# An attention-like block and a codebook layer on one core: tiles 0 and 1 together over the arriving context, and the first weights built in tiles 3 to 6

## The chip, the cores and the metric

The kernel runs on one core of a Trainium2 chip. The metric is the device time of the whole program in microseconds, as the median of several runs. A core has TensorE (matrix multiply, results in the eight PSUM banks), VectorE, ScalarE, GpSimd and SyncE, which only issues transfers here. Each engine works through its own list in order; semaphores tie the lists together. In the profile they are PE, DVE, ACT, POOL and SP, and the names of the tools in the code are `nc.vector`, `nc.scalar` and so on.

## The reference

Cut to what matters:

```python
x = x + fake_quant(layernorm(x)) @ fake_quant(ctx)        # x: 2 x 1024 x 2048, ctx: 2 x 2048 x 2048
h = layernorm(x)
# cw = rows of codebooks (32 x 128 x 64) picked by centroids (32 x 32); W = rows picked by codes (32 x 2048)
dots = h @ cw.T                                           # 32 scores of a token
dots = (dots - mean(dots)) * rsqrt(var(dots) + 1e-5) * ln_weight
m = softmax(dots) > 0.5
y = (h @ W.T + bias) * (any(m over scores) & repeat(any(m over tokens), 64))
out = x + y
```

`fake_quant` rounds to 256 steps; the kernel keeps codes of 8 bits and multiplies them as whole numbers.

## The kernel before

The 2048 tokens are 16 tiles of 128; tiles 0 to 7 belong to the first batch and its context, 8 to 15 to the second. There are two phases.

**Main phase, tiles 0 to 15.** For each tile: `bn1` (L1299, VectorE) takes the statistics of x, GpSimd's `ln1` (L814) makes scale and offset, `quantise` (L864, ScalarE) writes q1 as bytes, `turn_q1` (L1064, TensorE) transposes it in eight pieces, `drain_q1T` (L874, ScalarE) copies it out. Then come 64 matmuls of 512 columns (`product`, L1099, shown as L1101) into banks 0 to 3, one sum of 16 matmuls a bank. `residual` (L1324, VectorE) adds x to each sum and takes the statistics of the result x1. `ln2`, `normalise` (L879) give x2; `turn_x2` (L1074) transposes it in four groups into banks 5 and 6, `drain_hi` (L885, ScalarE) and `drain_lo` (L1341, VectorE) split it in two halves of 16 bits, and `score` (L1084) makes the 32 scores into bank 7, kept by `keep_score`. The work on x2 of a tile is placed between the matmuls of the next one, at places (sum, k) fixed in the code (`USUAL` and `LATE`, L1104).

**The context.** It is loaded as eight k of two halves, 1.05 MB each, into four stage buffers (`load_ctx`, L572). `quantise_ctx` (L1310, VectorE, shown as L1321) makes bytes of it (c8), and `widen` (L893 on ScalarE, L901; L1353 on VectorE, L1358) makes 16-bit values (q2). Of the first context VectorE widens only k=7. The second context is quantised by VectorE during tiles 0 to 6, two halves a tile, through two stage buffers, and widened in tiles 7 and 8 as those release the first.

**The first weights.** `w0` holds 16 pieces of the codebook layer's first weights. VectorE finds the absolute maximum of the codebooks (L1376), TensorE and VectorE reduce it over the partitions (L1164 to L1378), and scaled high and low codebooks follow (L1391, L1393). A piece is built as a one-hot of the codes (L1410) times the codebooks: four matmuls of 512 columns (`build`, L1153, shown as L1158), drained by ScalarE (L917) or VectorE (L1415). All 16 pieces are built between the parts of tile 0, three in a k (`CHUNKS`, L300). The score weights `cw` (64 small matmuls, L1176) are made before tile 0.

**Order.** SyncE loads x of tile 0, five small scalars, codes, centroids and codebooks, stores codes and centroids as bytes and loads them back, and loads context parts between and behind (L582 to L606). `tile_by_pairs` (L1134) runs tile 0 over k as the parts arrive; tile 1 begins after it. Tiles 2 to 5 are a loop on TensorE, and others on the other engines.

**Last phase.** After tile 15, 112 steps of 24 matmuls (L1270) multiply x2 by the weights, with more weights built between (L1241). The change doesn't touch their work.

## Time and profile before

| | us |
|---|---|
| median of 3 runs (lowest, highest) | 979.32 (978.76, 981.11) |
| profiled execution, its own time | 982.69 |
| its span, first to last instruction | 980.9 |
| TensorE busy | 917.5 (94%) |
| VectorE busy | 657.4 (67%) |
| ScalarE busy | 336.1 (34%) |
| GpSimd busy | 54.4 (6%) |
| mean granted clock of TensorE | 0.989 |

The page divides the span into 40 slices; TensorE's busy tenths are 0, 6, 6, 8 in the first four and 9 from the fifth on, its clock is below 9 tenths only in the third. A line of a group gives the source line, the engine, what is written and read with shapes, the count, busy time and mean duration, and the idle time before with what ended it. A granted clock of 1.00 is 2.4 GHz, 0.5 is 1.2 GHz. Busy times of neighbouring matmuls overlap, since they are pipelined; the distance between their starts is the price of one.

### The profile page before, as it was taken

What the parts mean: (1) busy time and instruction counts of PE and PEld (TensorE: products, weight loads), DVE (VectorE), ACT (ScalarE), POOL (GpSimd) and SP (SyncE); (2) the same over time, 40 slices, a digit from 0 to 9 for tenths busy, and PEclk for the clock granted to TensorE, in tenths of its full rate; (3) what the DMA queues carried; (4) which work ended last, traced back from release to release, by engine and by line L of the source; (5) the groups of instructions that cost most, each with busy time, mean ns of one, the idle gap of its engine ahead of it and who ended that gap; (6) DMA issues with size and microseconds to landing.
All of it is one profiled execution on the core that took longest, in us unless ns stands there. A gap on an engine that the chain in (4) does not pass through costs nothing.

```text
span 980.9 us, 13305 instructions
## 1 busy us (share of the span) xinstructions
PE 917.5 (94%) x5011; PEld 423.5 (43%) x5011; DVE 657.4 (67%) x1038; ACT 336.1 (34%) x416; POOL 54.4 (6%) x158
## 2 busy tenths in 40 slices
PE   0668999999999999999999999999999999999998
PEld 0213555444444454444444444444444444444443
DVE  5788877788767437387888656656648476584733
ACT  2883454486545322223232233331123121221200
POOL 0021110121111010000000000000000000000000
PEclk9989999999999999999999999999999999999999
DMA  7997987836998967588775675253644536445232
GB/s 227 412 343 280 312 311 266 304 137 212 295 276 256 275 237 230 176 241 226 207 208 188 193 250 171 87 182 107 205 151 139 172 89 204 145 157 178 86 109 74
DMA packets 97403, 203.95 MB, mean 208 GB/s; under 512 B 37280, under 2 KB 38560, under 8 KB 92960
## 3 DMA queue, kind: packets, MB, share of 16 engines
q1 hardware_dynamic: 97344, 203.15, 64.4%
q8 instruction: 38, 0.62, 0.2%
q14 instruction: 21, 0.17, 0.1%
HBM read 136.99 MB, written 58.79 MB: 200 GB/s over the span
## 4 chain that ended last, share of the span: by engine, by line
PE 71%; DMA 11%; DVE 10%; issue 4%; ACT 2%; SPq 1%; POOL 1%; DVEq 0%; ACTq 0%; POOLq 0%
PE ps L1270 56%; PE ps L1101 9%; DMA r_ctx<-in_ctx 7%; PE ps L1241 4%; DVE r_big L1321 3%; DVE r_mid L1331 1%; DMA r_mid<-in_ctx 1%; ACT r_q1T L877 1%; DVE r_mid L1343 1%; DMA r_x<-in_L_ffn_codebooks 1%; DVE r_q1T L1549 1%; DVE r_big L1561 1%; DVE stats L1334 1%; DMA r_x<-in_x 1%; DMA r_ctx<-x2T_spill 0%
## 5 line engine op out<-in xcount | busy, mean ns | idle before, releaser
L1101 PE MATMUL ps<-r_big,r_q1T 128*128 128x512 f16 x1024 | 240.6, 390 | 5.9 <-DVE r_mid L1331 2.5
L1270 PE MATMUL ps<-r_big,r_ctx 128*128 128x512 f16 x768 | 169.4, 379 | 0.0
L1101 PEld LDWEIGHTS ps<-r_big,r_q1T 128*128 128x128 f16 x1024 | 99.4, 100 | 127.7 <-issue 16.1
L1270 PEld LDWEIGHTS ps<-r_big,r_ctx 128*128 128x128 f16 x768 | 73.5, 98 | 94.2 <-issue 8.2
L1270 PE MATMUL ps<-r_big,r_x 128*128 128x512 f16 x480 | 104.9, 379 | 0.8 <-issue 0.8
L1270 PE MATMUL ps<-r_big 128*128 128x512 f16 x480 | 104.9, 379 | 0.0
L1270 PE MATMUL ps<-w,r_ctx 128*128 128x512 f16 x384 | 84.5, 379 | 0.2 <-DMA r_ctx<-x2T_spill 0.2
L1021 ACT ACTIVATE r_q1T<-ps 128x512 f32<-128x512 f32 x32 | 18.9, 592 | 170.2 <-PE ps L1270 170.2
L1270 PEld LDWEIGHTS ps<-r_big,r_x 128*128 128x128 f16 x480 | 46.8, 98 | 57.7 <-ACT ps L1004 1.2
L1270 PEld LDWEIGHTS ps<-r_big 128*128 128x128 f16 x480 | 47.0, 98 | 56.6
L1028 ACT ACTIVATE r_big<-ps 128x512 f16<-128x512 f32 x72 | 37.6, 600 | 77.1 <-PE ps L1241 77.1
L1331 DVE SCALAR_TENSOR_TENSOR r_mid<-ps,sv,r_x 128x512 f32<-128x512 f32 x56 | 41.6, 742 | 24.8 <-PE ps L1101 13.0
L883 ACT ACTIVATE r_x<-r_mid,ab 128x2048 f32<-128x2048 f32 x16 | 33.5, 2094 | 70.1 <-POOL ab L838 70.1
L1270 PEld LDWEIGHTS ps<-w,r_ctx 128*128 128x128 f16 x384 | 37.0, 98 | 45.5 <-issue 2.3
L1645 DVE TENSOR_TENSOR r_x<-ps,r_ctx 128x512 f32<-128x512 f32 x16 | 11.0, 688 | 64.1 <-PE ps L1270 64.1
L1304 DVE BATCH_NORM_STATS2 stats<-r_x 128x6 f32<-128x512 f32 x56 | 35.0, 674 | 24.5 <-DMA r_x<-in_x 24.4
L1561 DVE TENSOR_TENSOR r_big<-ps,r_big 128x512 f16<-128x512 f32 x72 | 49.1, 683 | 0.0
L1021 ACT ACTIVATE r_x<-ps 128x512 f32<-128x512 f32 x32 | 19.0, 599 | 85.4 <-PE ps L1270 75.0
L1334 DVE BATCH_NORM_STATS2 stats<-r_mid 128x6 f32<-128x512 f32 x64 | 44.4, 694 | 2.2
L901 ACT ACTIVATE r_big<-r_big,sv 128x2048 f16<-128x2048 uint8 x22 | 43.0, 1994 | 2.9 <-DVE r_big L1321 2.9
L877 ACT ACTIVATE r_q1T<-ps,sv 128x2048 f16<-128x2048 uint8 x16 | 31.5, 1966 | 33.5 <-PE ps L1071 33.5
L1270 PE MATMUL ps<-w,r_x 128*128 128x512 f16 x192 | 42.1, 379 | 0.0
(167 smaller groups left out, 1089.6 us busy)
## 6 DMA issues: line engine op xcount, KB each, us to landing
r_ctx<-in_ctx SPq DMA_DIRECT2D x24, 1024.0 KB, 9.0
r_ctx<-x2T_spill SPq DMA_DIRECT2D x48, 512.0 KB, 4.4
x_spill<-r_mid SPq DMA_DIRECT2D x32, 512.0 KB, 4.6
r_x<-in_x SPq DMA_DIRECT2D x28, 512.0 KB, 5.5
x2T_spill<-r_mid SPq DMA_DIRECT2D x12, 1024.0 KB, 6.2
r_ctx<-x_spill SPq DMA_DIRECT2D x48, 256.0 KB, 3.9
out<-r_ctx SPq DMA_DIRECT2D x48, 256.0 KB, 3.7
r_mid<-codes_u SPq DMA_DIRECT2D x34, 256.0 KB, 5.4
```

The lines of the kernel that those rows point to most:

```text
L877: nc.scalar.activation(q1T[t.odd], ps[:, 4, :].bitcast(U8), ACT.Identity, bias=nz1).then_inc(q1T_ready, 1)
L883: nc.scalar.activation(x2, x1, ACT.Identity, bias=ab2[:, 2:3], scale=ab2[:, 0:1]).then_inc(x2_ready, 1)
L901: nc.scalar.activation(q2[:, k, :, cols], c8[:, k, :, cols], ACT.Identity, bias=nz2).then_inc(q2_act, 1)
L1021: nc.scalar.activation(dst, ps[:, bank(n), :], ACT.Copy, scale=-1.0 if name == "P4" else 1.0).then_inc(y_copied, 1)
L1028: nc.scalar.activation(W[link.to][:, link.k, 0, :], ps[:, link.bank, :], ACT.Copy).then_inc(w_hi, 1)
L1101: return pe.matmul(ps[:, n, :], lhs[:, k, :, e], q2[:, k, e, n * NB:(n + 1) * NB], start=(k == 0 and e == 0), stop=(k == KP - 1 and e == 1))
L1241: mm = pe.matmul(ps[e * SUB:(e + 1) * SUB, link.bank, :], cb[:, 2 * link.books + e, :], hot[link.u % 4][:, e * NB:(e + 1) * NB], start=(li ...
L1270: mm = pe.matmul(ps[:, bank(n), :], x[k][:, v, :], w[:, k, u, :], start=(name == "P4" and k == 0 and i == 0), stop=(k == 7 and i == 2), sk ...
L1304: bn = nc.vector.bn_stats(stats1[:, n, :], xt[x_at(t)][:, n * NB:(n + 1) * NB])
L1331: nc.vector.scalar_tensor_tensor(x1[:, cols], ps[:, n, :], ss, xt[x_at(t)][:, cols], ALU.mult, ALU.add).then_inc(x1_written, 1)
L1334: bn = nc.vector.bn_stats(stats2[:, n, :], x1[:, cols])
L1561: nc.vector.tensor_tensor(w[:, link.k, 1, :], ps[:, link.bank, :], w[:, link.k, 0, :], ALU.subtract).then_inc(w_lo, 1)
```

## The change

- TensorE runs tiles 0 and 1 together: `part_of` does 8 matmuls of one tile for one k; tile 1 has banks 4 to 7. Tile 1's sums are added in place over its x.
- SyncE issues context parts right behind x of tile 0, with x of tiles 1 and 2 and the codes and codebooks among them. The four scalars go by ScalarE's queue, and the layer norm's weights have a semaphore of their own.
- VectorE also widens the second half of k = 3 to 6 of the first context. ScalarE quantises the first half of each k of the second context.
- The maximum over partitions is made by GpSimd. `cw` is made in the middle of tile 2; piece 0 of w0 in tile 3, and five pieces in each of tiles 4, 5 and 6, all through banks 5 and 6 and drained by ScalarE. The codes for them are loaded in four parts.
- w0's room serves as x slot of tile 2, codebooks, codes, centroid one-hots and tile 1's transposed x2 until then. In the last phase two buffers in r_x swap places.
- Tiles 2 to 7 are written out instead of looped; turns, scores and sums have other places in them.

```diff
...
-        xt = [r_x[:, 0:D], r_x[:, D:2 * D], r_big[:, KP * 2 * N + 6 * D:KP * 2 * N + 8 * D].bitcast(F32)]
+        w0_room = w0[:, :, :, :].rearrange("p w v n -> p (w v n)")
+        xt = [r_x[:, 0:D], r_x[:, D:2 * D], w0_room[:, 0:2 * D].bitcast(F32),
+              r_big[:, KP * 2 * N + 6 * D:KP * 2 * N + 8 * D].bitcast(F32)]
...
+        cb32 = w0_room[:, 2 * D:4 * D].bitcast(F32)
...
+        def main_bank(t, n):
+            return n + 4 if isinstance(t.t, int) and t.t == 1 else n
+        def q_bank(t):
+            return {0: 4, 1: 5, 2: 0}.get(t.t, 4) if isinstance(t.t, int) else 4
+        def builds(t):
+            return {3: range(0, 1), 4: range(1, 6), 5: range(6, 11), 6: range(11, 16)}.get(t, range(0))
...
-            return h == 0 if b else k == KP - 1
+            return h == 0 if b else k == KP - 1 or (h == 1 and k >= 3)
+        def c8_by_act(b, k, h):
+            return b == 1 and h == 0
...
                 sp.dma_start(stage[i], ctx_v[b][k, h]).then_inc(ctx_loaded[i], 16)
             load_x(Tile(0), 0)
             load_x(Tile(0), 1)
-            for c, src in ((s1_c, s1), (s2_c, s2), (z1_c, z1), (z2_c, z2), (lnw_b[:, :], lnw)):
-                sp.dma_start(c, src.partition_broadcast(P)).then_inc(consts_loaded, 16)
+            load_ctx(0, 0, 0)
+            load_ctx(0, 0, 1)
+            load_x(Tile(1), 0)
+            load_x(Tile(1), 1)
+            load_ctx(0, 1, 0)
+            load_ctx(0, 1, 1)
+            sp.dma_start(lnw_b[:, :], lnw.partition_broadcast(P)).then_inc(lnw_loaded, 16)
             sp.dma_start(codes32, codes).then_inc(codes_loaded, 16)
             sp.dma_start(cent32, centroids).then_inc(cent_loaded, 16)
+            load_ctx(0, 2, 0)
+            load_ctx(0, 2, 1)
             sp.dma_start(cb32, codebooks.rearrange("c j s -> j c s")).then_inc(cb_loaded, 16)
+            load_ctx(0, 3, 0)
+            load_ctx(0, 3, 1)
...
-            load_ctx(0, 0, 0)
-            load_ctx(0, 0, 1)
+            load_ctx(0, 4, 0)
+            load_ctx(0, 4, 1)
+            load_x(Tile(2), 0)
+            load_x(Tile(2), 1)
+            load_ctx(0, 5, 0)
+            load_ctx(0, 5, 1)
...
-            for k in range(1, KP):
+            for k in (6, 7):
                 load_ctx(0, k, 0)
                 load_ctx(0, k, 1)
...
+            load_ctx(1, 0, 0)
+            load_ctx(1, 0, 1)
+            def load_codes0(g):
+                wait(sp, hot0_ready, 4 * g - 4)
...
+                sp.dma_start(codes0[g % 2], codes_dram[0, 8 * g:8 * g + 8, :].rearrange("c n -> (c n)")
+                             .partition_broadcast(P)).then_inc(codes0_loaded, 16)
...
+            for h in range(2):
+                sp.wait_ge(x1_written, 2 * h + 2)
+                load_x(Tile(3), h)
+                store_x1(Tile(0), h)
+            load_ctx(1, 1, 0)
+            load_ctx(1, 1, 1)
+            for h in range(2):
+                sp.wait_ge(x1_written, 4 + 2 * h + 2)
+                store_x1(Tile(1), h)
+            sp.wait_ge(codes_stored, 16)
+            load_codes0(0)
+            load_codes0(1)
+            sp.wait_ge(x1_written, 8 + 2)
+            store_x1(Tile(2), 0)
+            load_ctx(1, 2, 0)
+            load_ctx(1, 2, 1)
+            store_xT(Tile(0), 0)
+            sp.wait_ge(x1_of_1_stored, 32)
+            sp.wait_ge(x2_ready, 2)
+            load_x(Tile(4), 0)
+            load_x(Tile(4), 1)
+            sp.wait_ge(x1_written, 8 + 4)
+            store_x1(Tile(2), 1)
+            store_xT(Tile(1), 0)
+            tile(Tile(3), more_ctx=True)
+            load_codes0(2)
+            tile(Tile(4), more_ctx=True)
+            load_codes0(3)
+            tile(Tile(5), more_ctx=True)
+            tile(Tile(6), more_ctx=True)
+            tile(Tile(7), more_ctx=True, at_once=True)
...
             ln1(Tile(1))
+            pool.wait_ge(w_abs, 1)
+            nc.gpsimd.partition_all_reduce(wmax, wpow[:, 0:1], P, bass.bass_isa.ReduceOp.max).then_inc(w_all, 1)
+            ln1(Tile(2))
             ln2(Tile(0))
-            walk(pool, tile, 1, 6)
-            tile(Tile(7))
-            tile(Tile(8))
+            ln2(Tile(1))
+            ln1(Tile(3))
+            ln2(Tile(2))
+            for t in range(3, 9):
+                tile(Tile(t))
...
+            def quantise_ctx(k):
+                i, n = stage_of(1, k, 0)
+                act.wait_ge(ctx_loaded[i], n * 16)
+                q2_wait(act, 0, k, 0)
...
+                nc.scalar.activation(c8[:, k, :, 0:N // 2], stage[i], ACT.Identity, bias=z2_c,
+                                     scale=rs[:, 1:2]).then_inc(c8_act, 1)
+            def drain_w0(w):
+                act.wait_ge(w0_built, w + 1)
...
+                nc.scalar.activation(w0[:, w, :, :], w_ps, ACT.Copy).then_inc(w0_drained, 1)
...
+            for c, src in ((s1_c, s1), (s2_c, s2), (z1_c, z1), (z2_c, z2)):
+                act.dma_start(c, src.partition_broadcast(P)).then_inc(consts_loaded, 16)
...
-            for k in range(KP):
+            for k in range(KP - 1):
                 for h in range(2):
                     if not q2_by_dve(0, k, h):
                         widen(0, k, h)
...
+                if k == 0:
+                    quantise(Tile(1))
+                if k == 1:
+                    drain_q1T(Tile(1))
                 if k == 5:
-                    quantise(Tile(1))
...
+                    quantise(Tile(2))
+            drain_q1T(Tile(2))
+            quantise_ctx(0)
+            normalise(Tile(0))
             act.wait_ge(cw_done, 1)
-            drain_q1T(Tile(1))
+            nc.scalar.activation(cw[:, :, :], cw_ps, ACT.Copy).then_inc(cw_ready, 1)
+            quantise(Tile(3))
+            drain_hi(Tile(0), 0)
+            drain_hi(Tile(0), 1)
+            quantise_ctx(1)
+            drain_q1T(Tile(3))
+            drain_hi(Tile(0), 2)
+            drain_hi(Tile(0), 3)
+            normalise(Tile(1))
+            quantise_ctx(2)
+            for g in range(G):
+                drain_hi(Tile(1), g)
...
+                ws = builds(t.t) if isinstance(t.t, int) else ()
+                if isinstance(t.t, int) and 3 < t.t < TB:
+                    quantise_ctx(t.t - 1)
+                for w in ws[:2] if len(ws) > 1 else ():
+                    drain_w0(w)
                 normalise(before)
+                for w in ws[2:3]:
+                    drain_w0(w)
                 drain_hi(before, 0)
                 drain_hi(before, 1)
                 if not last:
                     quantise(Tile(t.t + 1, t.half + t.odd, 1 - t.odd))
                 drain_hi(before, 2)
                 drain_hi(before, 3)
...
+            for t in range(3, 7):
+                tile(Tile(t))
+            quantise_ctx(6)
...
             normalise(Tile(6))
             widen(1, *mine[0])
             drain_hi(Tile(6), 0)
             drain_hi(Tile(6), 1)
+            quantise(Tile(8))
             widen(1, *mine[1])
-            quantise(Tile(8))
+            quantise_ctx(7)
             widen(1, *mine[2])
...
+            def part_of(t, k):
+                for n in range(4):
+                    if n % 2 == 0:
+                        q2_wait(pe, 0, k, n // 2)
+                    for e in range(2):
+                        mm = product(t, k, e, n)
+                    if k == KP - 1:
+                        mm.then_inc(main_done, 1)
+                    if (t.t, k, n) == (1, KP - 2, 3):
+                        pe.wait_ge(x1_written, 1)
+                        turn_q1(Tile(2))
...
+            def build_w0(w, turned):
+                pe.wait_ge(hot0_ready, w + 1)
+                pe.wait_ge(lo_ready, 4 * turned)
+                wait(pe, w0_drained, w)
+                build(w, w, w_ps, hot0[w % 2], w0_built)
...
+            pe.wait_ge(q1T_ready, 1)
+            part_of(Tile(0), 0)
+            part_of(Tile(0), 1)
+            turn_q1(Tile(1))
+            pe.wait_ge(q1T_ready, 2)
+            part_of(Tile(1), 0)
+            part_of(Tile(1), 1)
+            for k in range(2, KP - 2):
+                part_of(Tile(0), k)
+                part_of(Tile(1), k)
+            part_of(Tile(0), KP - 2)
+            part_of(Tile(0), KP - 1)
+            part_of(Tile(1), KP - 2)
+            part_of(Tile(1), KP - 1)
...
+            def between_2(n, k):
+                if (n, k) == (2, 2):
+                    build_cw()
+                if (n, k) == (3, 0):
                     pe.wait_ge(cw_ready, 1)
...
+                    turn_pair(Tile(0), 0)
+                if (n, k) == (3, 4):
+                    turn_pair(Tile(0), 2)
+                if (n, k) == (3, 2):
+                    turn_q1(Tile(3))
+            tile_between(Tile(2), between_2)
+            def between_3(n, k):
+                if (n, k) == (0, 4):
+                    pe.wait_ge(x1_written, 8)
+                    score(Tile(0))
+                if (n, k) == (0, 6):
+                    turn_pair(Tile(1), 0)
+                if (n, k) == (1, 6):
+                    turn_pair(Tile(1), 2)
+                if (n, k) == (2, 3):
+                    pe.wait_ge(score_kept, 1)
+                    score(Tile(1))
+                if (n, k) == (2, 4):
+                    turn_pair(Tile(2), 0)
+                if (n, k) == (3, 1):
+                    turn_pair(Tile(2), 2)
+                if (n, k) == (3, 3):
+                    turn_q1(Tile(4))
+                if (n, k) == (3, 7):
+                    build_w0(0, 3)
+            tile_between(Tile(3), between_3)
...
+                def between(n, k):
+                    if (t.t, n, k) == (4, 0, 4):
+                        pe.wait_ge(score_kept, 2)
+                        score(Tile(2))
+                    if (n, k) in ((0, 2), (0, 6), (1, 2)):
+                        build_w0(ws[((0, 2), (0, 6), (1, 2)).index((n, k))], t.t - 1)
+                    if (n, k) == (1, 6):
+                        pe.wait_ge(w0_drained, ws[2] + 1)
+                        turn_pair(Tile(t.t - 1), 0)
+                    if (n, k) == (2, 5):
+                        turn_pair(Tile(t.t - 1), 2)
+                    if (n, k) == (3, 3):
+                        build_w0(ws[3], t.t)
+                    if (n, k) == (3, 4):
+                        turn_q1(Tile(t.t + 1))
+                    if (n, k) == (3, 6):
+                        build_w0(ws[4], t.t)
+                    if (n, k) == (3, 7):
+                        score(Tile(t.t - 1))
+                tile_between(t, between)
...
             for k in range(KP):
...
+                quantise_ctx(0, k, 0)
+                quantise_ctx(0, k, 1)
+                if k < KP - 1 and q2_by_dve(0, k, 1):
+                    widen(0, k, 1)
+                if k == 0:
+                    bn1(Tile(1))
+                if k == 2:
+                    dve.wait_ge(codes_loaded, 16)
+                    nc.vector.tensor_copy(codes8, codes32).then_inc(codes8_ready, 1)
+                    dve.wait_ge(cent_loaded, 16)
+                    nc.vector.tensor_copy(cent8, cent32).then_inc(cent8_ready, 1)
+                if k == 3:
+                    dve.wait_ge(cb_loaded, 16)
+                    nc.vector.tensor_reduce(wpow[:, 0:1], cb32, AX.X, ALU.max, apply_absolute_value=True).then_inc(w_abs, 1)
                 if k == 4:
-                    bn1(Tile(1))
+                    bn1(Tile(2))
+                if k == 5:
+                    scale_weights()
+                if k == 6:
+                    low_weights()
             widen(0, 7, 0)
             widen(0, 7, 1)
             dve.wait_ge(c8_ready, 2 * KP)
-            quantise_ctx(1, 0, 0)
+            for n in range(4):
+                residual(Tile(0), n)
             quantise_ctx(1, 0, 1)
             for n in range(4):
-                residual(Tile(0), n)
-            quantise_ctx(1, 1, 0)
+                residual(Tile(1), n)
+            bn1(Tile(3))
+            residual(Tile(2), 0)
             quantise_ctx(1, 1, 1)
-            def tile(t, more_ctx=False, last=False):
+            residual(Tile(2), 1)
+            drain_lo(Tile(0), 0)
+            drain_lo(Tile(0), 1)
+            residual(Tile(2), 2)
+            drain_lo(Tile(0), 2)
+            drain_lo(Tile(0), 3)
+            residual(Tile(2), 3)
...
```

## Rows read from the trace of the kernel before

**Rows 1.** The windows view of the whole span: stretch, its length, busy us (count) by engine, PEclk, DMA share, GB/s

```profile
0.00:100.80 100.80, 55.49 (x332) 23.10 (x332) 75.33 (x100) 56.70 (x40) 11.65 (x31) 0.93 0.88 314
100.80:188.26 87.46, 86.12 (x599) 45.81 (x599) 67.58 (x120) 41.08 (x35) 12.18 (x45) 1.00 0.84 297
188.26:229.48 41.22, 36.86 (x250) 19.21 (x246) 30.82 (x52) 31.03 (x22) 10.39 (x18) 0.96 0.48 171
```

**Rows 2.** Waits of TensorE from 0 to 101 us: total us, times, longest

```profile
PE ps L1164 <- DVE wpow L1376: 17.1, 1, 17.1
PE ps L1158 <- DVE r_x L1410: 7.7, 5, 4.1
```

**Rows 3.** Timeline of TensorE from 22 to 75 us: start, busy us, line, operation, idle before

```profile
40.46 1.90 PE L1101 MATMUL ps<-r_big,r_q1T 128*128 128x512 f16 x8
46.98 3.46 PE L1101 MATMUL ps<-r_big,r_q1T 128*128 128x512 f16 x8
63.70 0.41 PE L1158 MATMUL ps<-r_x,cbh 128*64 128x512 f16 x2 [4.10 <-DVE r_x L1410]
```

**Rows 4.** Timeline of TensorE from 45 to 245 us

```profile
107.45 1.09 PE L1080 MATMUL ps<-id,r_x 128*128 128x128 f32 x8
116.61 0.63 PE L1094 MATMUL ps<-cw,r_mid 128*128 128x64 f16 x16
117.48 7.07 PE L1101 MATMUL ps<-r_big,r_q1T 128*128 128x512 f16 x32
204.57 1.03 PE L1071 MATMUL ps<-id,q 128*128 128x128 f16 x8 [1.63 <-ACT q L871]
229.48 12.25 PE L1101 MATMUL ps<-r_big,r_q1T 128*128 128x512 f16 x56
```

**Rows 5.** Groups of VectorE instructions by shape, 0 to 230 us: busy us, mean ns, idle before

```profile
L1304 DVE BATCH_NORM_STATS2 stats<-r_x 128x6 f32<-128x512 f32 x40 | 25.3, 678 | 24.5 <-DMA r_x<-in_x 24.4
L1331 DVE SCALAR_TENSOR_TENSOR r_mid<-ps,sv,r_x 128x512 f32<-128x512 f32 x34 | 25.1, 739 | 1.0 <-DMA x_spill<-r_mid 1.0
L1334 DVE BATCH_NORM_STATS2 stats<-r_mid 128x6 f32<-128x512 f32 x33 | 22.9, 694 | 1.1
L1321 DVE TENSOR_SCALAR r_big<-r_ctx,sv 128x2048 uint8<-128x2048 f32 x16 | 21.1, 1337 | 3.3 <-DMA r_ctx<-in_ctx 3.3
L1358 DVE TENSOR_SCALAR r_big<-r_big,sv 128x2048 f16<-128x2048 uint8 x10 | 12.2, 1262 | 0.0
L1393 DVE SCALAR_TENSOR_TENSOR cbl<-r_x,sv,cbh 128x2048 f16<-128x2048 f32 x1 | 2.4, 2350 | 0.0
L1376 DVE TENSOR_REDUCE wpow<-r_x 128x1 f32<-128x2048 f32 x1 | 2.3, 2285 | 2.5 <-DMA r_x<-in_L_ffn_codebooks 2.5
```

**Rows 6.** Groups of ScalarE instructions by shape, 0 to 230 us

```profile
L901 ACT ACTIVATE r_big<-r_big,sv 128x2048 f16<-128x2048 uint8 x22 | 43.0, 1994 | 2.9 <-DVE r_big L1321 2.9
L871 ACT ACTIVATE q<-r_x,sv 128x2048 uint8<-128x2048 f32 x10 | 20.9, 2093 | 18.1 <-POOL sv L826 18.1
L877 ACT ACTIVATE r_q1T<-ps,sv 128x2048 f16<-128x2048 uint8 x10 | 19.7, 1966 | 11.0 <-PE ps L1071 11.0
L890 ACT ACTIVATE r_mid<-ps 128x512 f16<-128x512 f32 x32 | 17.2, 587 | 4.8 <-PE ps L1080 4.8
L917 ACT ACTIVATE w<-ps 128x1024 f16<-128x1024 f32 x12 | 11.9, 1015 | 1.1 <-PE ps L1158 1.0
```

**Rows 7.** The DMA view from 13 to 62 us, in 40 equal slices

```profile
GB/s 173 129 214 371 398 334 273 298 395 428 428 381 398 418 418 421 415 411 405 405 411 418 398 411 421 398 411 418 401 411 418 398 415 405 264 244 374 361 395 324
```

**Rows 8.** GpSimd's instructions of line 807, then its timeline

```profile
L807 POOLq MODIFY_POOL_CONFIG  x2: 11/11/11, 1.1 to 1.2; - x2
...
12.82 0.14 POOL L807 IOTA sv<- 128x1 f32 x1 [11.71 <-issue]
13.21 0.18 POOL L817 TENSOR_TENSOR sv<-sv 128x1 f32<-128x1 f32 x1
61.85 1.83 POOL L819 TENSOR_TENSOR sv<-sv 128x1 f32<-128x1 f32 x1
```

394 lines of the change are left out of this document (215 added, 179 removed).

## The prediction

> **What bounds the kernel now.** I read the windows first. TensorE is busy 55.49 of the first 100.8 us at a granted clock of 0.93, 86.12 of the next 87.46, and 36.86 of the 41.22 up to 229.48, where tile 9 begins [rows 1, 4]. From there on its work and order don't change, so I ask one thing: when does tile 9 start. The waits name the early loss: 17.1 us for the maximum of the codebooks (L1376), then 7.7 us in five pieces for the one-hots of w0 (L1410) [rows 2]. Meanwhile the context comes in at about 410 GB/s from some 25 us on, but not before: the first slices hold 129 to 398 [rows 7]. So in the first stage TensorE is starved by the order of the loads, and after 100.8 it is nearly full: a matmul of 512 columns costs (7.07 - 1.90) / (32 - 8) = 0.215 us at full clock [rows 3, 4]. Tile 9 starts earlier only if idle time is filled and the work pushed back stays gapless.
>
> **1. Arrival: where tile 2 starts.** Before, it starts at 100.8 [rows 1]. Loads up to the last half of context 0: three x tiles of 1.05 MB, 16 halves of 1.05 MB, codes and codebooks 1.3 MB, 21.3 MB in all. At 410 GB/s from about 2.3 us that is 54 us. The codebooks come in short pieces; I add 3 us: 57. The four stage buffers make VectorE the closer limit. From the first half of k=3 (11.7 MB, 31 us) it has, with the groups' means [rows 5]: k=3 two quantisings 2.7, one widening 1.3, the absolute maximum 2.3; k=4 2.7 + 1.3 + statistics of tile 2 2.7; k=5 2.7 + 1.3 + scale and high codebooks about 2.2; k=6 2.7 + 1.3 + 2.35 + one-hot 0.7; k=7 2.7 + two widenings 2.5. Sum 31.4, with 1 for waits on halves: 31 + 32.4 = 63.4. ScalarE widens 16 - 6 = 10 halves (2.0 each), with two quantisings of x (2.1), two drains of q1T (2.0) in front of it [rows 6]: from 20 to about 56 us, under the cover of VectorE. TensorE has 16 parts of 8 matmuls, 1.7 us each. It waits at tile 0's k=7 until 63.4, then does 4 matmuls, tile 1's k=6, the turn of tile 2's q1 and tile 1's k=7: 0.9 + 1.7 + 0.5 + 1.7; the drain of q1T (2.0) overlaps the last, so tile 2 could start at 68.5. But it will have idled some 5 us by then: 4.10 idle before 63.70 was followed by slow matmuls, and one group of 8 took 3.46 where another took 1.90 [rows 3]. 1.2 GHz for the eight or so matmuls of the last parts adds 1.6. Tile 2 at 70, **-30.8 us**. Bounds 66 (VectorE's extras all fit into gaps) and 76 (all 24 at the low clock, and 3 us late data).
>
> **2. What is pushed behind it.** 16 builds of four matmuls, 64 x 0.215 = 13.8; the centroid weights, 64 small matmuls at the score's 0.87 / 32 = 0.027, 1.7; tile 0's turns, 2 x 1.0; its score 0.87 (117.48 - 116.61) [rows 4]. **+18.4**; all of it ran in idle time before. Bounds 15 (turns and score fall into gaps that stand anyway) and 22 (a fifth of it at the low clock).
>
> **3. Gaps from tile 2 to tile 9.** Content per tile: 64 x 0.215 = 13.8, turns 2.0, q1 0.5 (half of the slow 1.03), score 0.87 [rows 4]. Before: seven tiles, 14.0 of turns, 3.5, 6.1: 120.2 of 128.7, so 8.5 us of gaps. After, I walked the in-order lists of each engine:
> - Tile 2: score weights need banks 5 and 6 from tile 1's third sum, ready in time. Tile 3's q1 comes late, behind eight residuals and bn1 on VectorE (a residual with its statistics 1.43) [rows 5]. 1.4.
> - Tile 3: ScalarE's quantise_ctx(2) stands ahead of tile 1's drains and waits for a load issued only after tile 2's second sum and quantise_ctx(1). Two turns wait for drains, and the second pair of tile 2 waits for two residuals in front of drain_lo. 3.6.
> - Tiles 4 to 6: five builds each. w_ps is one buffer, so a build waits for the drain (1.0 [rows 6]) of the one before. Eight matmuls lie between builds, 1.7 us, and ScalarE's queue has the drains in the right order. ScalarE's load is about 15 us and VectorE's 16 us of a 21 us tile. 1.0 in all.
> - Tile 7: before, ScalarE quantised q1 of tile 8 late and TensorE waited 1.63 for it [rows 4]. Now one more 2 us quantise_ctx(7) and one more widening lie between that quantising and the drain of q1T: bn1(8) ends at about +8.4 of tile 7 (its x load is issued only when tile 6's last sum is read), GpSimd takes 3.7 beside VectorE's widenings (one step alone took 1.83 [rows 8]), and then ScalarE 2.1 + 2.0 + 2.0 + 2.0 + 1.2 + 2.0 = 11.3 [rows 6] ends at +23. TensorE could be through at +16.3. 6.8.
> - Tile 8: it starts after that idle time at the low clock, eight to ten matmuls at double price, 2.0.
> Sum 14.8, against 8.5: **+6.3**. The sum over 1 to 3: -30.8 + 18.4 + 6.3 = **-6.1**, tile 9 at 223.4. Bounds of part 3: no gap at all (-14.8) and a doubling of them (+14.8).
>
> **4. Small edits.** Scalars on ScalarE's queue: they gate the first quantising on VectorE; now they land behind at most two loads instead of behind lnw, 2 us earlier, covered since the data itself comes at 7 to 10 us. ScalarE's start is gated by GpSimd's 12.82 [rows 8], which stays. Loops written out, x slots, sum and score places: the same instructions; 0, with bounds of 1 us either way for instruction fetch. c8's first halves moved to ScalarE: 8 x 1.34 off VectorE, 8 x 2.1 on ScalarE [rows 5, 6], counted in 3. The softmax's wait on lnw: loaded 300 us before.
>
> **Two rules weighed.** GpSimd sat idle 11.71 us between the pool configuration at 1.1 and its iota at 12.82 [rows 8]. The new maximum over partitions comes after another such configuration, in mid-arrival. Its input is ready at about 38.7; with the row's 11.7 it ends at 50.4, and scaling is due at 49.6: 0.8, inside the 1 us for waits. The Trainium skill (GPSIMD Engine Reference, 2.1 Instruction dispatch) says that the first call into freshly loaded code pays a load of about 6 us that no instruction shows; by that, an estimate, it ends at 44.7 and costs nothing. The trace has about twice that.
>
> The slices hold 398 to 421 GB/s for most of the arrival [rows 7]. The Trainium skill (DMA: Bandwidth & Descriptors, Where 436 GB/s comes from) says that loads from HBM are bound near 358 GB/s for one core. By that, an estimate, the last half lands at 65 us, tile 2 starts 4 us later, and the sum is -2.1. The trace disagrees with it.
>
> **Rivals.**
> - A, the forecast: -6.1.
> - B, the pushed work stays gapless. Tile 4 to 6 in my walk show that it can, and VectorE's load falls by a half context per tile. If only tile 2's, 3's and 8's small gaps stay (half of 14.8), tile 9 is at 216: -13.5, so 966. Against it: the chain in tile 7 is plain in the queue's order.
> - C, the moved work is not hidden. Each of tiles 4 to 6 waits once per build for ScalarE: 15 x 0.4 = +6, profiled time about 982.6, no change. For it: TensorE's waits for w drains, of which the earlier stage had some; against it: 1.7 us between builds against 1.0 for a drain.
> - D, slower. After the cross-partition maximum GpSimd needs the standard code again, and pays 11.71 a second time. ln1 of tile 2 then starts at about 50.4 + 11.7 = 62 instead of 45; with GpSimd's slow steps (6 us, 1.83 for one [rows 8]) ScalarE quantises tile 2 at 68 to 70 and only then widens the first half of k=6 (in order), ready at 72. Tile 0's k=6, k=7 and tile 1's follow: 7.4 us, at the low clock more; tile 2 at 81. That is +11 on A, +5 in all: 984. It decides when the widening comes later than VectorE's 63.4. Against it: after the iota GpSimd ran ordinary operations at once, at 13.21 [rows 8], and the trace shows no second configuration there.
>
> **Numbers.** Chances: A 0.47, B 0.25, C 0.15, D 0.13. The profiled execution took 982.69 us, span 980.9; its time less 6.1 is 976.6. The median shown is 979.32, 3.4 below the profiled one, and the saving comes off it as well: 979.3 - 6.1 = 973.2, rounded to 973. A's own range is 968 to 978. For 8 in 10 I reach to B's middle and beyond it a little, 962, since a gapless walk would give 958, and up to 981, between C and D. About 0.3% (2.9 us) is what a measurement can tell from no change. Faster by more: most of A (0.42), B (0.25) and a little of C: 0.71. Within it: 0.05 of A and most of C: 0.16. Slower: D: 0.13.
>
> **What would show it.** Tile 2's first matmul near 70 (part 1); the last widening of k=7 on VectorE near 63; TensorE idle some 5 us before it and at a granted clock of half in the slice after. From tile 2 to tile 9 about 153 us where there were 128.7; a wait of 5 to 7 us of the first matmul of tile 8 for the drain of q1T; about 5 us of waits in tiles 2 and 3 on drain_lo and ScalarE; none over 1 us in tiles 4 to 6. GpSimd's step between ln1 of tiles 1 and 2 without 12 us after it. After tile 9 the same 751.5 us within 1. I'm wrong if tile 2 starts before 64 or after 76, if tile 7 has no wait for q1T (then B), or if tile 9 to the end changes by over 2 us.

## The result, and the profile after

The changed kernel takes 980.64 us (median of 20, 977.57 to 984.64), the kernel before, timed beside it, 978.12 us (20 runs, 975.80 to 981.89). The ratio is 1.0024, 95% interval 1.0015 to 1.0034: a small loss, about 2.4 us, where 973 and a gain of 6.1 us were forecast. The median lies at the very edge of the stated range (962 to 981), and the change goes the other way; the one rival that was slower, D, had a chance of 0.13. The profiled execution took 979.73 us, its span is 977.9 us at a granted clock of 0.990.

The windows view of the kernel after, cut at the starts of tile 2 and tile 9 (stretch, its length, busy us (count) by engine, PEclk, DMA share, GB/s), answers [rows 1]:

```profile
0.00:76.10 76.10, 38.67 (x152) 15.10 (x153) 50.49 (x65) 32.85 (x19) 13.10 (x28) 0.91 0.89 316
76.10:188.26 112.16, 104.08 (x793) 52.85 (x794) 84.41 (x153) 75.07 (x64) 20.75 (x51) 1.00 0.84 299
188.26:227.16 38.90, 32.53 (x225) 17.29 (x224) 28.21 (x44) 33.02 (x23) 9.86 (x17) 0.96 0.51 181
```

Tile 2 starts at 76.10 us (100.80 before, 70 forecast) and tile 9 at 227.16 (229.48 before, 223.4 forecast). So 24.7 us were won ahead of tile 2 and 22.4 of them given back by tile 9: 151.06 us for seven tiles that took 128.68. In the mean of the two profiles that each kernel has (the second ones follow below) 22.3 were won and 22.9 given back. ScalarE is busy 75.07 + 33.02 = 108.1 us of these 151.1; in [rows 1] it was 72.1 of 128.7.

TensorE's waits of the kernel after up to 235 us (total us, times, longest) answer [rows 2]:

```profile
PE ps L1213 <- ACT q L964: 20.6, 3, 18.3
PE ps L1243 <- ACT r_big L992: 14.2, 6, 4.0
PE ps L1243 <- ACT r_q1T L970: 6.9, 3, 4.5
PE ps L1222 <- DVE r_mid L1583: 4.1, 3, 2.8
PE ps L1243 <- DVE r_big L1598: 2.5, 3, 1.5
```

The 17.1 us for the codebooks' maximum and the 7.7 us for one-hots are gone. What stands there now is the start (18.3 us until the first quantised tile) and the wait for each widened piece of context.

Its DMA view from 13 to 62 us, in 40 slices of 1.2 us, answers [rows 7]:

```profile
GB/s 425 421 421 411 405 411 336 147 195 361 408 405 381 243 217 216 213 364 375 391 381 386 421 421 421 411 381 421 425 401 418 403 268 316 401 415 421 421 418 415
```

There are two holes in the full rate: 336, 147 and 195 GB/s at 20 to 24 us and four of 213 to 243 at 29 to 34 us. A smaller dip, 268 and 316 at 52 to 55 us, was not traced to a load. Ahead of the view, from 0 to 13 us, the windows view has 228 GB/s. SyncE's order of issue, in the timeline of its queue (start, us, line, transfer, count), names them:

```profile
8.83 1.77 SPq L628 DMA_DIRECT2D w<-in_L_ffn_codes  x1
...
16.72 0.75 SPq L632 DMA_DIRECT2D w<-in_L_ffn_codebooks  x1
20.82 11.58 SPq L617 DMA_DIRECT2D r_mid<-in_ctx  x2
```

The codes (256 KB, into 32 partitions) and the codebooks (1 MB, in pieces of 256 bytes) stand ahead of k = 3. The last line also shows SyncE held up behind them: issuing the two halves of k = 3 took it 11.58 us. VectorE's timeline shows what that costs its list (start, us, line, operation, idle before):

```profile
31.05 1.21 DVE L1655 CAST w<-w 32x2048 uint8<-32x2048 int32 x1
...
37.15 1.35 DVE L1558 TENSOR_SCALAR r_big<-r_mid,sv 128x2048 uint8<-128x2048 f32 x1 [4.80 <-DMA r_mid<-in_ctx]
...
68.30 2.47 DVE L1598 TENSOR_SCALAR r_big<-r_big,sv 128x2048 f16<-128x2048 uint8 x2
```

The first half of k = 3 is quantised from 37.15 where 31 was forecast, and the last widening ends at 70.8 where 63.4 was. The list in between is 33.6 us long; 32.4 was forecast.

TensorE's timeline at the marks that the forecast named answers [rows 4]:

```profile
76.10 4.06 PE L1243 MATMUL ps<-r_big,r_q1T 128*128 128x512 f16 x18 [0.33 <-ACT r_q1T L970]
...
113.65 1.26 PE L1222 MATMUL ps<-id,r_x 128*128 128x128 f32 x8 [2.80 <-DVE r_mid L1583]
...
198.37 0.62 PE L1213 MATMUL ps<-id,q 128*128 128x128 f16 x8 [1.48 <-ACT q L964]
...
206.95 8.77 PE L1243 MATMUL ps<-r_big,r_q1T 128*128 128x512 f16 x32 [4.51 <-ACT r_q1T L970]
...
227.16 1.02 PE L1243 MATMUL ps<-r_big,r_q1T 128*128 128x512 f16 x4
```

The wait for tile 8's q1T is there (4.51 us, 6.8 forecast), and the 32 matmuls behind it take 8.77 us where 32 took 7.07 in [rows 4]: 1.7 us more at a granted clock of 0.80, 2.0 forecast. GpSimd's timeline answers [rows 8]:

```profile
44.70 2.41 POOL L938 PARTITION_ALL_REDUCE sv<-wpow  x1 [23.59 <-DVE wpow L1660]
55.88 1.20 POOL L905 TENSOR_TENSOR sv<-sv 128x1 f32<-128x1 f32 x1 [8.77 <-issue]
```

Rival D's second pause is there: 8.77 us between the reduction and the next ordinary operation, put down to no other engine. What that operation reads, the statistics of tile 2, was ready on VectorE at 51.1, so 4.8 us of the 8.77 delayed anything.

### The profile page after: what moved, and what is told of

The parts are those of the page before. It is cut to its first block, busy times and chain, and to the rows that moved or that the text cites. A ratio compares the mean times of both kernels' runs of the same rounds, so it can differ in the third digit from the quotient of the medians.

```text
span 977.9 us, 13087 instructions
## 1 busy us (share of the span) xinstructions
PE 912.9 (93%) x5008; PEld 420.2 (43%) x5008; DVE 646.8 (66%) x1028; ACT 348.2 (36%) x424; POOL 63.9 (7%) x159
## 4 chain that ended last, share of the span: by engine, by line
PE 75%; DVE 8%; DMA 7%; issue 4%; ACT 3%; POOL 1%; SPq 0%; ACTq 0%; POOLq 0%; DVEq 0%
PE ps L1502 56%; PE ps L1243 12%; PE ps L1473 4%; DMA r_ctx<-in_ctx 3%; DMA r_mid<-in_ctx 2%; DMA r_x<-in_x 1%; ACT r_q1T L970 1%; DVE r_big L1558 1%; DVE stats L1574 1%; DVE r_mid L1571 1%; DVE r_q1T L1840 1%; PE ps L1222 1%; DVE r_big L1852 1%; DMA x2T_spill<-r_mid 1%; PE ps L1236 1%
## 5 line engine op out<-in xcount | busy, mean ns | idle before, releaser
L1243 PEld LDWEIGHTS ps<-r_big,r_q1T 128*128 128x128 f16 x1024 | 97.4, 100 | 149.8 <-issue 19.4
L1502 PEld LDWEIGHTS ps<-r_big,r_ctx 128*128 128x128 f16 x768 | 73.5, 98 | 94.1 <-issue 8.2
L1571 DVE SCALAR_TENSOR_TENSOR r_mid<-ps,sv,r_x 128x512 f32<-128x512 f32 x48 | 35.7, 743 | 29.2 <-PE ps L1243 12.1
L976 ACT ACTIVATE r_x<-r_mid,ab 128x2048 f32<-128x2048 f32 x15 | 31.4, 2094 | 34.0 <-POOL ab L926 34.0
L1574 DVE BATCH_NORM_STATS2 stats<-r_mid 128x6 f32<-128x512 f32 x60 | 41.6, 694 | 2.1
L1502 PE MATMUL ps<-w,r_big 128*128 128x512 f16 x192 | 42.1, 379 | 0.0
L1847 DVE TENSOR_SCALAR r_q1T<-r_mid,sv 128x1024 f16<-128x1024 uint8 x32 | 23.8, 744 | 25.5 <-PE ps L1473 25.5
```

Source lines behind the costliest of these rows:

```text
L976: nc.scalar.activation(x2, x1_of(t), ACT.Identity, bias=ab2[:, 2:3], scale=ab2[:, 0:1]).then_inc(x2_ready, 1)
L1243: return pe.matmul(ps[:, main_bank(t, n), :], lhs[:, k, :, e], q2[:, k, e, n * NB:(n + 1) * NB], start=(k == 0 and e == 0), stop=(k == KP ...
L1502: mm = pe.matmul(ps[:, bank(n), :], x[k][:, v, :], w[:, k, u, :], start=(name == "P4" and k == 0 and i == 0), stop=(k == 7 and i == 2), sk ...
L1571: nc.vector.scalar_tensor_tensor(x1_of(t)[:, cols], ps[:, main_bank(t, n), :], ss, xt[x_at(t)][:, cols], ALU.mult, ALU.add).then_inc(x1_wr ...
L1574: bn = nc.vector.bn_stats(stats2[:, n, :], x1_of(t)[:, cols])
L1847: nc.vector.tensor_scalar(dst, first, lane, None, ALU.is_equal).then_inc(hot_ready, 1)
```

## The experiments

All ratios are to the kernel before, timed on the same chip. Its medians in the six rounds lie between 977.67 and 980.0, so that ratios of different rounds are compared only roughly. The profiled starts of tile 2 and tile 9 are set beside them in the table at the end of this section.

**The kernel before, once more.** No edit.

> The kernel before, unchanged, for a second trace. Its first profiled execution took 982.69 us, its median over 20 runs is 978.12. Theory 1 (the first profile was an untypical execution): this one lies near 978, and the difference sits in one stretch, most likely before tile 9 (229.5 then), so that the true gain of the change up to tile 9 is not the 2.3 us that the two traces show but nothing or a loss. Theory 2 (execution times differ between traced and untraced runs, evenly): it lies near 982.5 again, with tile 9 at 229.5.

Measured: 976.92 us for this one profiled execution, span 975.1. Its timeline of TensorE at the start of tile 2, which answers the windows of [rows 1]:

```profile
98.28 6.63 PE L1101 MATMUL ps<-r_big,r_q1T 128*128 128x512 f16 x30
```

Tile 2 starts at 98.28 where the first profile had 100.80, tile 9 at 226.12 (229.48), and the rest takes 749.0 us (751.4). The first profile of before, on which the forecast stands, was 4.6 us over its median of 978.12. It was untypical, as theory 1 has it, but the difference sits in several stretches and not in one.

**ScalarE widens again what it widened before.**

```diff
-            return h == 0 if b else k == KP - 1 or (h == 1 and k >= 3)
+            return h == 0 if b else k == KP - 1
```

> The changed kernel with one part undone: ScalarE widens the second halves of k=3 to 6 of the first context again, 4 x 1.28 us off VectorE's list. Theory 1 (VectorE's list from k=3 on, 37.15 to 70.76 in the trace, ends last): tile 2 starts 4 to 5 us earlier than 76.1, at 71 to 72, and the time is 3 to 5 us below the changed kernel's 980.6, 976 to 977. Rival (the arriving data or ScalarE's own list of 2.0 us widenings ends last): tile 2 starts at 76 or later, and the time is 980 to 984.

Measured: 979.33 us, ratio 1.0003 (0.9993 to 1.0013); tile 2 at 76.99. VectorE's list, 5 us shorter, ended at 69.98 instead of 70.76: it waited for data before the halves of k = 5 (0.98 and 2.45 us) and of k = 6 (0.46 and 1.22). So the list alone does not set its own end; the arriving context stands right behind it. That tile 2 even starts 0.9 us later is TensorE's clock: the last 16 matmuls ahead of the turn of q1 take 5.48 us at 0.69, where the changed kernel took 3.79 at 1.00 (see its second profile below).

**Tile 8's q1T drained ahead of the widenings.** In ScalarE's tile 7 two widenings and `quantise_ctx(7)` move behind the drains:

```diff
-            widen(1, *mine[1])
-            quantise_ctx(7)
-            widen(1, *mine[2])
             drain_hi(Tile(6), 2)
             drain_hi(Tile(6), 3)
             drain_q1T(Tile(8))
+            widen(1, *mine[1])
+            quantise_ctx(7)
+            widen(1, *mine[2])
```

> The changed kernel with ScalarE's order changed in tile 7: the last two drains of tile 6 and the drain of tile 8's q1 come before the widening of (k=1), quantise_ctx(7) and the widening of (k=2). Theory 1 (the 4.51 us wait before tile 8 and the slow matmuls behind it are set by that order): the wait goes, tile 8 starts at about 202.5 instead of 206.95 and its first 32 matmuls take 7 us instead of 8.77; tile 9 is 4 to 6 us earlier, the time 975 to 977. Rival (the widened context for tile 8 is late then and the wait only moves into tile 8): tile 9 at 226 to 227, the time 979.5 to 981.

Measured: 978.65 us, ratio 0.9996 (0.9982 to 1.0009). TensorE's timeline of this run in tile 8:

```profile
204.70 7.22 PE L1243 MATMUL ps<-r_big,r_q1T 128*128 128x512 f16 x32 [1.51 <-issue]
...
215.36 1.09 PE L1222 MATMUL ps<-id,r_x 128*128 128x128 f32 x8 [0.84 <-ACT r_x L976]
...
220.35 1.26 PE L1222 MATMUL ps<-id,r_x 128*128 128x128 f32 x8 [1.31 <-DVE r_mid L1583]
```

3.0 us of the wait and 1.55 us of slow matmuls go, and 0.84 + 1.31 come back later in the tile. From tile 2 to tile 9 it takes 148.84 us for 151.06, so 2.2 us are won where 4 to 6 were expected: the wait was only shortened, to 1.51 us.

**The low halves behind tile 0's residuals.** `low_weights()` (3.1 us of VectorE) moves from k = 6 of context 0 to behind the four residuals of tile 0.

> The changed kernel with the low codebooks and the centroid one-hots (2.34 + 0.74 us on VectorE) behind tile 0's residuals instead of in front of k=7. Theory 1 (VectorE's list ends last): tile 2 starts 3 us earlier, at 73, and the time is 2 to 3 us lower, 978. Rival (data or ScalarE): no earlier start, 980 to 982, since tile 1's residuals and tile 3's statistics come 3 us later.

Measured: 981.46 us, ratio 1.0027 (1.0015 to 1.0040). VectorE's last widening ends at 69.01, 1.8 us earlier, but tile 2 starts at 75.63, only half a microsecond earlier, since the last 16 matmuls run at a clock of 0.67. The turn of tile 3's q1 then waited 3.32 us for ScalarE, whose input came from the statistics now queued behind the moved work. Tile 9 at 229.95. Moving this work of VectorE behind context 0 bought nothing.

**The codebooks in long pieces.**

```diff
-            sp.dma_start(cb32, codebooks.rearrange("c j s -> j c s"))
+            sp.dma_start(cb32, codebooks.rearrange("c j s -> (c j s)").rearrange("(p f) -> p f", p=P))
```

> The codebooks (1 MB) are loaded in one contiguous run for each partition instead of 256-byte pieces, so their values stand in other places (part of the computation is changed); nothing else differs from the changed kernel. Theory 1, the small tables hold up the context: at 29 to 34 us the transfers ran at about 215 GB/s where 400 and more were reached later, so 1 MB costs 4.9 us where 2.5 would do: k = 3 lands 2 to 2.5 us earlier (37.15 to about 35), tile 2 starts at 74 (76.10), the time is about 979 against 980.6. Rival 2, the four staging buffers and the first loads set the arrival: k = 3 lands at 37 as before and the time stays 980.6. Rival 3, transfers come earlier but TensorE at its lower clock or ScalarE takes their place: k = 3 at 35 and tile 2 still at 76.

Measured: 978.13 us, ratio 0.9992 (0.9977 to 1.0007). The hole at 29 to 34 us is gone from the DMA view of this run (13 to 62 us); the one at 20 to 24 us, the codes, stays:

```profile
GB/s 415 425 428 398 411 415 283 157 295 405 411 415 425 411 411 411 411 405 394 422 415 411 411 411 408 411 411 408 398 367 402 411 421 415 405 415 415 401 408 415
```

SyncE's issue of k = 3, which took 11.58 us, takes 4.35 in this run:

```profile
20.62 4.35 SPq L617 DMA_DIRECT2D r_mid<-in_ctx  x2
```

k = 3 is quantised from 34.30 (37.15), tile 2 starts at 72.23, tile 9 at 223.73: nothing but the length of the pieces, and with it the place of the values, was changed, and tile 9 moved by 3.4 us with it. Theory 1 stands, with a little more than it named (34.3 for 35, 72.2 for 74). The Trainium skill (DMA: Bandwidth & Descriptors, Why small descriptors are slow) gives a 256-byte piece an overhead of 27%; the slices show more, about 217 GB/s for 410.

**The codebooks, then codes and centroids too, behind context 0.** The load of the codebooks follows that of k = 7. VectorE takes the maximum behind tile 0's residuals, scales behind tile 1's, and makes the low halves behind tile 3's statistics; the reduction on GpSimd follows ln2 of tile 0. In the second kernel codes and centroids are loaded there too, and it has the order of tile 7 from above.

```diff
             for k in (6, 7):
                 load_ctx(0, k, 0)
                 load_ctx(0, k, 1)
+            sp.dma_start(codes32, codes).then_inc(codes_loaded, 16)
+            sp.dma_start(cent32, centroids).then_inc(cent_loaded, 16)
+            sp.dma_start(cb32, codebooks.rearrange("c j s -> j c s")).then_inc(cb_loaded, 16)
```

> The codebooks are loaded behind the last half of context 0; VectorE takes their largest value behind tile 0's residuals, scales them behind tile 1's residuals, and makes the low halves behind tile 3's statistics; GpSimd reduces over the partitions after the normalisation of tile 2 and the scales of tile 0. Theory 1: 5 us of transfer go from before k = 3, which lands at 32 to 33 (37.15), and k = 7, which landed at about 65, lands at 60; VectorE also has 9 us less in its list: tile 2 starts at 70 to 71 (76.10). In tile 2 the moved work is late as in the run with the low halves behind: 3 to 4 us of it come back as a wait for the quantised tile 3, so tile 9 at 224 to 225 (227.16) and a time of 978. Rival 2: k = 3 lands at 35 or later, tile 2 not before 74, and the time is 981 to 984, since the moved work is paid. Rival 3: k = 3 lands at 32 but tile 2 at 74 or later, since TensorE at its lower clock sets it.

> As the run with the codebooks behind, and the codes and centroids are loaded behind context 0 too (their narrowing and storing follow tile 0's residuals), and in tile 7 ScalarE drains tile 8's transposed activations ahead of the widening, as in the run that did only this. Theory 1: another 2 to 3 us of slow transfers leave the stretch before k = 3, which lands at 30 to 31, and tile 2 starts at 68 to 69; tile 8's order gives 2 us as before; together 6 us less than the changed kernel at tile 9, about 221, less 3 to 4 for tile 2's and 3's waits: 975 to 976, under both kernels. Rival 2: k = 3 at 35 or later and the time 979 to 982. Rival 3: the later stores of codes or centroids hold up SyncE's queue or the centroid weights, tile 2 takes over 25 us (19 to 20 in the changed kernel), and the time is 980 or more.

Measured: with the codebooks behind 985.33 us, ratio 1.0056 (1.0039 to 1.0073), slower than any of its expectations: k = 3 comes at 32.15 and tile 2 at 72.88, but TensorE then waits 7.82 us before the centroid weights, and tile 9 starts at 234.39. With all three behind 979.84 us, ratio 1.0001 (0.9987 to 1.0014), tile 2 at 68.98. The second run's DMA view from 13 to 62 us:

```profile
GB/s 418 418 411 421 415 398 395 401 395 415 411 405 415 411 401 418 411 401 415 415 401 411 415 405 411 415 405 411 411 405 408 408 411 401 144 159 232 218 201 51
```

Its VectorE at the first half of k = 3:

```profile
29.84 1.35 DVE L1558 TENSOR_SCALAR r_big<-r_mid,sv 128x2048 uint8<-128x2048 f32 x1 [1.23 <-DMA r_mid<-in_ctx]
```

And its TensorE at the start of tile 2 and in it:

```profile
68.98 7.95 PE L1243 MATMUL ps<-r_big,r_q1T 128*128 128x512 f16 x36 [0.34 <-ACT r_q1T L970]
86.13 0.24 PE L1337 MATMUL ps<-w,cbh 128*64 128x32 f16 x2 [9.21 <-DVE w L1635]
```

No hole is left up to 54 us, k = 3 comes at 29.84 and tile 2 starts at 69, near the 70 of the forecast's part 1. But this is not part 1 made true: 1.3 MB less stand ahead of k = 3 (3.2 us at 410 GB/s), the first 13 us still move only 230 GB/s, and some 7.5 us of work on the codebooks are gone from VectorE's list, which now waits for the data of k = 7. And the centroid weights, whose codebooks are now late, hold TensorE for 9.21 us in tile 2. GpSimd sat idle 6.95 us before the reduction (VectorE's maximum was ready 1.1 us into them) and 7.47 after it.

**Half of the pushed builds' matmuls.** In each build of the first weights the two matmuls with the codebooks' low halves are left out.

> Each of the 16 builds of the first weights in tiles 3 to 6 leaves out the matmuls with the low halves of the codebooks (2 of 4 matmuls, so the first weights are wrong); drains, one-hots and everything else stay. It prices the pushed work. Theory, TensorE sets tiles 2 to 9 and the builds are paid in full: 32 matmuls of 0.216 us are 6.9 us less from tile 3 to tile 9, and the tail is unchanged: 980.6 - 6.9 = 973.7 or up to 1 more. Rival: the builds lie partly in time in which TensorE would wait for ScalarE or VectorE anyway, and less than 4 us come back; time 976.6 or more.

Measured: 977.71 us, ratio 0.9988 (0.9975 to 1.0001): 3.5 us less than the changed kernel's 1.0024, not 6.9. Why is seen in the timeline of the changed kernel, one build between products of tile 6:

```profile
168.93 0.41 PE L1324 MATMUL ps<-r_big,cbh 128*64 128x512 f16 x2
169.16 0.38 PE L1324 MATMUL ps<-r_big,cbl 128*64 128x512 f16 x2
169.48 1.90 PE L1243 MATMUL ps<-r_big,r_q1T 128*128 128x512 f16 x8
```

From the build's start to the next product it is 0.55 us, not 4 x 0.215 = 0.86: the two matmuls of a pair fill 64 columns each (128*64), and the second pair starts 0.23 us after the first. They run side by side. The Trainium skill (TensorE: Matmul & The Clock Gate, Part 3: Packing small matmuls) says the same of small tiles of the array; this trace agrees. 16 builds leave out 16 x 0.23 = 3.7 us then, and about that came back: 3.5 us by the ratios, 2.7 to 2.9 from tile 2 to tile 9 in the profiles.

**The changed kernel, once more.** No edit.

> The changed kernel once more, unchanged, with a second profile. If its first profile is typical, tile 2 starts within 1 us of 76.1, tile 9 within 1 us of 227.2, and the stretch behind tile 9 takes 750.7 within 1; the ratio to the kernel before is 1.0024 within 0.0015. If instead its executions differ as those of the kernel before did (975.1 and 980.9 us of span), tile 2 or the stretch behind tile 9 moves by 2 us or more.

Measured: 980.99 us, ratio 1.0019 (1.0007 to 1.0031); profiled span 979.3, own time 981.15. Tile 2 at 78.30, tile 9 at 229.63, the rest 749.7. k = 3 came at 37.18, as in the first profile; tile 2 still moved by 2.2 us. VectorE's last widening ended at 70.70 (70.77). So the arrival repeats to 0.1 us, and what TensorE does with it doesn't. Its timeline in the first profile:

```profile
64.63 3.49 PE L1243 MATMUL ps<-r_big,r_q1T 128*128 128x512 f16 x8 [2.84 <-ACT r_big L992]
69.64 1.04 PE L1243 MATMUL ps<-r_big,r_q1T 128*128 128x512 f16 x4 [1.52 <-DVE r_big L1598]
```

and in the second:

```profile
63.29 1.90 PE L1243 MATMUL ps<-r_big,r_q1T 128*128 128x512 f16 x8 [1.46 <-ACT r_big L992]
69.56 6.23 PE L1243 MATMUL ps<-r_big,r_q1T 128*128 128x512 f16 x16 [4.37 <-DVE r_big L1598]
```

In the second, GpSimd's scale for tile 2 was ready 1.3 us earlier (59.08 for 60.42), so ScalarE widened its half of k = 6 earlier and TensorE did its 8 matmuls earlier and at full clock. It then sat idle for 4.37 us in one piece, and its next 16 matmuls took 6.07 us at a granted clock of 0.56. In the first it had idled 2.84 us before the 8 matmuls, which ran at 0.53, then only 1.52, and the 16 took 3.79 us at 1.00. The difference, 2.3 us, is the whole difference in the start of tile 2. The other profiles agree: over the sixteen profiles of the changed kernel and its variants, the two with 1.5 us of idle time before these 16 matmuls have them at 1.00, the fourteen with 2.1 to 5.3 us at 0.53 to 0.69. No run changes this idle time alone.

**The maximum turned by TensorE, the centroid weights in tile 3.** On the kernel with all three behind: VectorE takes the maximum after two residuals of tile 0; TensorE turns it and spreads it in tile 2, as the kernel before did.

```diff
+                if (n, k) == (0, 4):
+                    pe.transpose(max_row, wpow[:, 0:1], id32[:, :]).then_inc(w_turned, 1)
+                if (n, k) == (1, 1):
+                    pe.matmul(max_col, ones_row, wpow[0:1, 1:2], start=True, stop=True).then_inc(w_all, 1)
...
-                if (n, k) == (2, 2):
-                    build_cw()
+                if (n, k) == (0, 3):
+                    pe.wait_ge(lo_ready, 4)
+                    build_cw()
```

> As the run with everything behind context 0, with the 9.21 us wait for the centroid weights taken out by a change of order: the maximum of the codebooks is taken after two residuals of tile 0 and goes over the partitions by a transposition and a matmul of TensorE in tile 2, as in the kernel before, so GpSimd loads no other code; the centroid weights are built in tile 3 (from n = 0, k = 3) and tile 0's scores move from there to n = 1; VectorE makes the low halves between the residuals of tile 2. Theory 1: tile 2 starts at 69 to 70.5 as there and the wait is gone, with 2 to 4 us coming back as waits for tile 3's quantised input or tile 0's scales; tile 9 at 219 to 221 (227.16 in the changed kernel) and a time of 972 to 974 on the scale where the changed kernel has 980.6. Rival: TensorE has no room for 7 us less in tiles 2 and 3, since VectorE's list (the moved 9 us) now sets them; the start of tile 4 stays at about 121 (121.6 in the changed kernel with its products of n = 0 done) and the time stays at 977 to 979.

Measured: 977.88 us, ratio 0.9986 (0.9975 to 0.9998). Tile 2 at 69.59, tile 9 at 225.12: 155.5 us in between. TensorE late in tile 2:

```profile
90.73 1.97 PE L1225 MATMUL ps<-id,r_x 128*128 128x128 f32 x8 [5.61 <-DVE r_mid L1596]
```

VectorE in tile 3:

```profile
102.09 0.19 DVE L1601 COPY score_lo<-ps 128x32 f32<-128x32 f32 x1 [4.16 <-PE ps L1241]
```

First TensorE waits 5.61 us for low parts that stand behind the moved work in VectorE's list, then VectorE waits 4.16 us for the scores that I had put later on TensorE. The rival is right on the time (the gain of 7 us is gone by tile 4). Its reason, VectorE's length, was not told apart from the mutual order of the two lists: both waits are for work placed late in the other's list.

**The low parts before the first residual of tile 3.** On that kernel, `drain_lo(Tile(2), 0)` and `(.., 1)` move ahead of `residual(Tile(3), 0)`, two places up.

> As the run with the turned maximum, and in tile 3 VectorE makes the low parts of tile 2's first two turned groups before the first residual of tile 3 instead of behind the second. It removes the wait of 2.8 us before the second pair of turns (3.16 in the run with everything behind context 0). Theory: that wait falls to under 0.5 and tile 4 starts 2 to 2.8 us earlier, another 2 us off the time: 970 to 972 on the same scale. Rival: the residuals that now come later hold tile 4's products or the next tile's scales, and the time is that of the run without it within 0.5.

Measured: 979.87 us, ratio 1.0011 (0.9998 to 1.0024). The wait of 1.39 us before the second pair is gone, and a wait of 2.40 us before the first build of w0 at 119.22 has come (0.30 before). The rival is the nearer, but the time is 2.0 us above that of the run without the edit, not within 0.5. Part of this lies ahead of the edit (a wait of 2.24 us for the scales in tile 2) and was not explained.

**The codes alone behind context 0.** Only the load of the codes moves behind k = 7, and its narrowing and store behind tile 0's residuals; tile 7 has the order from above.

> The codes (256 KB, to 32 partitions) are loaded behind the last half of context 0 and their narrowing (1.15 us on VectorE) and store stand behind tile 0's residuals; centroids and codebooks keep their places; in tile 7 ScalarE drains tile 8's transposed activations ahead of the widening. Theory: the codes alone hold up the context by 3 to 4 us (tile 2 at 72.9 with only the codebooks behind, at 69.0 with the codes behind too), so k = 3 lands at 33.5 to 34 (37.15), tile 2 starts at 72.5 to 73.5 (76.1), and since only 1.15 us of VectorE's work moves, the gain lasts: tile 9 at 222 (225.4 with the order of tile 7 alone), ratio 0.996 to 0.997. Rival: the gain seen there came from the codebooks' and codes' bytes together with VectorE's freed list, and with the codebooks in place the last widening stays near 70: tile 2 at 75 or later, ratio 0.999 to 1.001.

Measured: 978.72 us, ratio 0.9988 (0.9974 to 1.0003). k = 3 comes at 35.06 (37.15), 2.1 us earlier where 3.1 to 3.6 were expected; VectorE waits 6.18 us before it, for a load that stands behind the codebooks' slow pieces. The last widening ends 2.1 us earlier too (68.62), but tile 2 starts at 76.51: the last 16 matmuls take 6.36 us at a clock of 0.54. Tile 9 at 224.81. The theory is missed (72.5 to 73.5, ratio 0.996 to 0.997) and the rival's numbers are nearly met (75 or later, 0.999 to 1.001). The codes cost 2 us of arrival, less than the comparison of the two runs above made me think.

**The same, with tile 3 in another order.** 

```diff
-            residual(Tile(3), 1)
             drain_lo(Tile(2), 0)
             drain_lo(Tile(2), 1)
+            residual(Tile(3), 1)
             make_hot0(0)
-            make_hot0(1)
             residual(Tile(3), 2)
             drain_lo(Tile(2), 2)
             drain_lo(Tile(2), 3)
+            make_hot0(1)
```

> As the run with the codes late, and in tile 3 VectorE makes the low parts of tile 2's first two turned groups one residual earlier and the second one-hot of w0 one residual later (behind the low parts). If the order is at fault, the wait of 2.8 us before the second pair of turns falls to 1.4 or less and the next low parts end 0.7 earlier: tile 4 starts 0.7 to 1.4 us earlier, ratio 0.995 to 0.996. If VectorE's list as a whole sets tile 3, the wait only moves to the first build of w0 or to tile 4, and the ratio is that of the run with the codes late within 0.0005.

> The run with the codes late, tile 8's drain first and the order of tile 3 changed, repeated. If its gain stands, the ratio lies within 0.9940 to 0.9971 again, tile 2 starts at 74.4 to 76.5 and tile 9 at 221 to 222.5. If the first result was a run of early starts, the ratio is 0.998 and tile 9 is at 223.5 or later.

> The changed kernel with the order of VectorE in tile 3 alone: the low parts of tile 2's first turned groups one residual earlier, w0's second one-hot one residual later. If tile 3's order is worth what the waits show, it is 0.5 to 1.5 us (2.8 us of wait become about 2.4 in two places), ratio 1.001 against 1.0019 to 1.0024 of the changed kernel. If it is worth the whole difference of 3.3 us between the two earlier runs, the ratio is 0.999 or less.

Measured: with the codes late 975.47 us, ratio 0.9955 (0.9939 to 0.9971); the same kernel again 975.49 us, ratio 0.9978 (0.9963 to 0.9992); the order of tile 3 alone 979.05 us, ratio 1.0015 (1.0004 to 1.0026). This version beats both kernels, by 0.2 to 0.45% the one before and by 0.4 to 0.7% the changed one; the two ratios differ because the kernel before took 980.0 and 977.7 us beside them. TensorE of the repeated run:

```profile
110.02 1.25 PE L1222 MATMUL ps<-id,r_x 128*128 128x128 f32 x8 [1.09 <-DVE r_mid L1583]
...
115.33 0.41 PE L1324 MATMUL ps<-r_big,cbh 128*64 128x512 f16 x2 [1.02 <-DVE r_mid L1583]
...
221.22 2.10 PE L1243 MATMUL ps<-r_big,r_q1T 128*128 128x512 f16 x9
```

The 2.80 us of tile 3 become 1.09 + 1.02. Alone on the changed kernel that order is worth under 1 us (1.0015 for 1.0019 to 1.0024); of the 3.3 us between the first two runs with and without it, 2.1 lay in the start of tile 2 (74.43 and 76.51), ahead of the place where their orders differ: the last widening ended 1.0 us earlier, and the last 16 matmuls took 5.30 us instead of 6.36 at the lower clock. Whether the repeated early start (73.79) is chance was not settled.

**The builds cut to one small matmul.** Each of the 16 builds becomes one matmul of 32 columns.

> The changed kernel with each of the 16 builds of the first weights cut to one matmul of 32 columns (the first weights are wrong); drains, one-hots and the order stay. It prices the pushed builds. With half of the matmuls left, the period of tile 5 fell from 21.42 to 20.99 while its waits for the drains rose from 0.53 to 1.12. Theory 1, two matmuls of one codebook half run side by side on TensorE (the pair took 0.41 us, and the next began 0.21 to 0.24 after it), so a build costs about 0.6 us: 16 builds are 10 us, tile 5 takes about 18.5 us and tile 9 starts 8 to 10 us earlier. Theory 2, ScalarE's and VectorE's lists (15 to 16 us of a 21 us tile, in order) stand close behind TensorE: tile 5 stays at 19.5 or more, waits of 1 us and more appear before turns and builds, and tile 9 starts less than 6 us earlier.

Measured: 976.84 us, ratio 0.9966 (0.9953 to 0.9978). From tile 2 (77.06) to tile 9 (224.41) it takes 147.35 us, 3.7 to 4.0 less than the changed kernel; by the ratios the whole is 5.2 to 5.7 us faster. From the turn of tile 6's q1 to that of tile 7's it takes 20.6 us where it took 21.4, although 5 x 0.55 us of matmuls are gone. TensorE of this run in tile 5:

```profile
149.08 1.09 PE L1222 MATMUL ps<-id,r_x 128*128 128x128 f32 x8 [1.49 <-ACT w L1015]
...
157.48 0.18 PE L1347 MATMUL ps<-r_big,cbh 128*64 128x32 f16 x1 [0.82 <-issue]
```

The wait for the drain before the turns rose from 0.53 to 1.49 us, and others came. Theory 2 holds: the drains and one-hots of the builds stand close behind TensorE. How much of the builds' price is theirs was not measured, since no run leaves them out.

The marks of all runs, from their timelines. "Last widening" is the end of the last widening of context 0 on VectorE:

| kernel | k = 3 quantised from | last widening | tile 2 | tile 9 | tile 2 to 9 | ratio to before |
|---|---|---|---|---|---|---|
| before, two profiles | | | 100.80, 98.28 | 229.48, 226.12 | 128.7, 127.8 | 1 |
| changed, two profiles | 37.15, 37.18 | 70.8, 70.7 | 76.10, 78.30 | 227.16, 229.63 | 151.1, 151.3 | 1.0024, 1.0019 |
| ScalarE widens | 37.34 | 70.0 | 76.99 | 227.58 | 150.6 | 1.0003 |
| q1T of tile 8 first | 36.37 | 69.8 | 76.52 | 225.36 | 148.8 | 0.9996 |
| low halves late | 37.42 | 69.0 | 75.63 | 229.95 | 154.3 | 1.0027 |
| codebooks in long pieces | 34.30 | 66.9 | 72.23 | 223.73 | 151.5 | 0.9992 |
| codebooks behind | 32.15 | 65.7 | 72.88 | 234.39 | 161.5 | 1.0056 |
| codes, centroids, codebooks behind | 29.84 | 62.0 | 68.98 | 227.63 | 158.7 | 1.0001 |
| the same, maximum turned | 29.78 | 62.1 | 69.59 | 225.12 | 155.5 | 0.9986 |
| the same, low parts first | 29.87 | 62.1 | 68.97 | 226.98 | 158.0 | 1.0011 |
| half of the builds' matmuls | 36.95 | 70.1 | 78.01 | 226.42 | 148.4 | 0.9988 |
| builds cut to one small matmul | 36.93 | 70.5 | 77.06 | 224.41 | 147.4 | 0.9966 |
| codes late | 35.06 | 68.6 | 76.51 | 224.81 | 148.3 | 0.9988 |
| codes late, tile 3's order | 34.96, 34.29 | 67.6, 67.0 | 74.43, 73.79 | 221.65, 221.22 | 147.2, 147.4 | 0.9955, 0.9978 |
| tile 3's order alone | 37.32 | 70.9 | 77.42 | 226.80 | 149.4 | 1.0015 |

## Why the prediction was wrong

The forecast was 973, the median is 980.6: 7.6 us. The terms below (+7.2, -2.2, +3.4, -1.3), from two profiles of each kernel, give 7.1 of them.

**Part 1, the step that failed: the arrival.** The forecast let all loads come at 410 GB/s from 2.3 us on and added 3 us for the codebooks' pieces to the last half only, at 57, not to the "31 us" of k = 3 on which VectorE's list was hung. k = 3 came at 37.2, 6.2 us late. Two slow transfers stand ahead of it: long pieces for the codebooks gave 2.85 us of the difference back, the codes behind context 0 gave 2.1, both with the centroids behind 7.3, bytes included. And the stream starts slowly: 228 GB/s from 0 to 13 us are 3.0 MB, where 410 from 2.3 us on would be 4.4, an estimate of 3.5 us that no run changed. Against these stands a slip: 11.7 MB count both halves of k = 3; up to its first half there are 10.8 MB, by the forecast's own rate 28.5 us and not 31. VectorE's list was nearly right (32.4 forecast, 33.6 measured). The way from the last widening to tile 2 was forecast at 6.6 us, with 1.6 for the lower clock; it took 5.3 in the first profile and 7.6 in the second, where the clock fell as foreseen. Tile 2 at 76.1 and 78.3 instead of 70 is +7.2 us in the mean: 6.2 of arrival, 1.2 of the list, -0.1 of the way. Both starts lie behind the 76 that the forecast named as a sign of being wrong. The bound of 76 allowed 3 us for late data and was named for that case; the case itself was put down as unlikely with no look at where in the order the slow pieces stood.

**Part 2, too dear; part 3, too cheap.** A build was priced as four matmuls in a row; the pairs run side by side, so 16 builds are 8.8 us by 0.55 each, not 13.8. Yet tile 2 to 9 took 151.2 us where 153.4 was forecast, not 148: what the matmuls did not cost, the gaps around them did. The named gaps were found: tile 8's q1T 4.51 (6.8), the slow matmuls behind it 1.7 (2.0), tile 3 2.80 (3.6), tile 2 0.75 + 0.89 (1.4). Not named was the wait of 1.48 us for q1 in tile 7, and tiles 4 to 6 have 3.4 us in five waits, one of them 1.10, where 1.0 in all and none over 1 were forecast. The two errors cancel to -2.2 us, so that the sum for this stretch came out near by luck. Leaving nearly all matmuls of the builds out gave back only 4 us of this stretch, which shows that in tiles 4 to 6 TensorE has ScalarE and VectorE right behind it. Rival C named that place, and priced it at 6 us in waits on the drains alone; the profile shows it in small pieces instead (0.53 us in each of tiles 5 and 6 by name). Its total, no change, is the nearest of the four.

**The baseline: +3.4 us, and -1.3 behind tile 9.** The sum was an absolute time (tile 9 at 223.4, then 751.5 us, then 1.8 outside the span: 976.7), and from it I took the 3.4 us by which the profiled execution lay above the median. But tile 9's start had been built up from zero; the offset of one execution of the old kernel had no place in it. The second profile of before shows where the first was longer: 2.5 us ahead of tile 2, 0.8 from tile 2 to 9, 2.4 behind. What follows tile 9 is 750.2 us in the mean of two profiles for both kernels (751.5 forecast), so that the change leaves it alone holds.

**Rival D** was right that GpSimd pauses a second time, and wrong on what it does to tile 2. In the first profile GpSimd paused 8.77 us, ln1 of tile 2 came at 55.9, ScalarE quantised tile 2 at 60.6 (68 to 70 named), and TensorE's part for k = 6 waited 2.84 us at 64.63 for a widening behind it. Right after, TensorE waited again, 1.52 us for VectorE's k = 7, which is later anyway. The point from which it decides lay 1.5 us away. In the second profile the same widening came 1.3 us earlier and tile 2 started 2.2 us later, for the clock as shown above. The first price (11.7 us from [rows 8]) was too high: over fourteen profiles 6.7 to 9.9 us pass behind the reduction. Ahead of it, where its input was not long in coming, GpSimd sat idle 6.36 and 6.95 us. The 6 us of the Trainium skill (GPSIMD Engine Reference, 2.1 Instruction dispatch) are near these two; the pause behind the reduction lies between them and the row at the kernel's start that I took.

**The rule on 358 GB/s** (the Trainium skill, DMA: Bandwidth & Descriptors, Where 436 GB/s comes from). By it the last half would land at 65. VectorE quantised it from 67.04 straight after other work, so the profile shows only that it had landed by then. Outside the holes and the dip the slices hold 361 to 425 GB/s, so this trace doesn't agree with the rule. Its number is near the mean of this stream, slow start and slow transfers included: 355 GB/s from 2.3 to 68 us.

**What stays open.** The two profiles of each kernel differ by only 0.6 us of span in the mean (978.0 and 978.6), the medians by 2.2 to 2.5. The profiled executions of before lay 1.4 us over their medians in the mean and those of the changed kernel 0.4 under theirs, which would close the gap, but that is scatter and no cause. In the kernel before, too, a stretch at the lower clock is most of the 2.5 us between its two starts of tile 2: six matmuls and the turn of q1 took 3.31 us at 0.52 in the first profile (from 95.18) and 1.74 at 1.00 in the second (from 94.00). Why GpSimd's steps and TensorE's waits move by a microsecond from one execution to the next was not found, nor the 2.4 us behind tile 9.

## What to carry to other kernels

Place a load not only by its bytes but by what it does to the stream it stands in: a table in short pieces or into few partitions, put between streamed blocks, delays every block behind it, and the delay belongs to the first consumer behind it, not to the last. An arrival that ends a stage a microsecond earlier is not yet a microsecond won: the same last widening was followed by tile 2 after 5.3 or 7.6 us, by the clock that TensorE had. When idle time ahead of the bottleneck is removed by pushing work into a full stage, the gain is what is left after that work is paid with its drains and waits; here 24.7 us won and 22.4 paid in the first profiles, 22.3 and 22.9 in the mean of two. A sum that is built from zero is compared with the median as it is; only a difference taken from one execution may carry that execution's offset.

## What the runs showed of the hardware

- A load of 1 MB in 256-byte pieces ran at 213 to 243 GB/s beside 401 to 425 for much of the context, 256 KB into 32 partitions at 147 to 195. With long pieces, and with the codes moved away, the one and the other hole was gone.
- Behind the load in short pieces SyncE took 11.58 us to issue two halves of context; with long pieces it took 4.35.
- Two matmuls of 64 output columns, on different halves of the array, ran side by side: 4 of 512 columns in 0.55 us.
- A reduction over the partitions on GpSimd was followed by 6.7 to 9.9 us without an operation (fourteen profiles), and preceded by 6.36 and 6.95 in the two where it did not have to wait long for its input.
- Two executions of the changed kernel differ by 2.2 us in the start of tile 2 with the context arriving at the same time to 0.1 us: 16 matmuls after 1.52 us of idle time took 3.79 us at a granted clock of 1.00, after 4.37 us they took 6.07 at 0.56.
